# Six small variance operations on VectorE instead of GpSimd, and the last output tile written and stored in two column halves

### What does this kernel compute?

```
x = x + layernorm(attention(layernorm(x)))     # causal, 16 heads of 128, D = 512, 2 x 1024 tokens
x = x + layernorm(ffn(layernorm(x)))
# layernorm(x) = (x - mean) / sqrt(var + 1e-5), over the 512 columns
# ffn: h1 = x w1q', h3 = x w3q', (silu(h1) * h3) w2q', hidden width 1365;
# w1q, w3q and w2q are ternary: each weight is -1, 0 or 1 times the mean absolute value of its matrix
```

### Which lines change?

The addition of eps (and, for k = 2, the multiplication by the squared scale) moves from GpSimd to VectorE, directly behind `bn_aggr`, for all six norms; it needs a wait on VectorE's own semaphore. GpSimd keeps the power. The last operation on output tile 1 is done as two operations on 256 columns each. SP stores the first 256 columns after the first of them, and ACT stores the other 256 columns from its own queue after the second, so that there is a DMA queue which the kernel before doesn't use. SP waits for one store more at the end.

```
@@ sync
             sp.wait_ge(s_fin, 2)
-            sp.dma_start(out[P:ROWS, :], fin[:, 1, :]).then_inc(s_out, 16)
-            sp.wait_ge(s_out, 16 * (1 + HK))
+            sp.dma_start(out[P:ROWS, 0:D // 2], fin[:, 1, 0:D // 2]).then_inc(s_out, 16)
+
+            sp.wait_ge(s_out, 16 * (2 + HK))
@@ gpsimd, rstd_of
-                pool.wait_ge(s_lmv[k], t + 1)
-                if k < 2:
-                    nc.gpsimd.tensor_scalar(l_var[:, col], l_mv[:, 2 * n + 1:2 * n + 2], EPS, None, ALU.add
-                                            ).then_inc(s_leps[k], 1)
-                else:
-                    nc.gpsimd.tensor_scalar(l_var[:, col], l_mv[:, 2 * n + 1:2 * n + 2], squared, EPS, ALU.mult, ALU.add
-                                            ).then_inc(s_leps[k], 1)
                 pool.wait_ge(s_leps[k], t + 1)
@@ scalar, behind all its work
+            act.wait_ge(s_fin, 3)
+            act.dma_start(out[P:ROWS, D // 2:D], fin[:, 1, D // 2:D]).then_inc(s_out, 16)
@@ vector, statistics
                 nc.vector.bn_aggr(l_mv[:, 2 * n:2 * n + 2], l_stats[:, 6 * n:6 * n + 6]).then_inc(s_lmv[k], 1)
+                dve.wait_ge(s_lmv[k], t + 1)
+                if k < 2:
+                    nc.vector.tensor_scalar(l_var[:, n:n + 1], l_mv[:, 2 * n + 1:2 * n + 2], EPS, None, ALU.add
+                                            ).then_inc(s_leps[k], 1)
+                else:
+                    nc.vector.tensor_scalar(l_var[:, n:n + 1], l_mv[:, 2 * n + 1:2 * n + 2], squared, EPS, ALU.mult, ALU.add
+                                            ).then_inc(s_leps[k], 1)
@@ vector, final
-                nc.vector.scalar_tensor_tensor(fin[:, t, :], fin[:, t, :], l_rstd[:, n:n + 1], x1[:, t, :], ALU.mult,
-                                               ALU.add).then_inc(s_fin, 1)
+                for cols in (slice(0, D),) if t == 0 else (slice(0, D // 2), slice(D // 2, D)):
+                    nc.vector.scalar_tensor_tensor(fin[:, t, cols], fin[:, t, cols], l_rstd[:, n:n + 1], x1[:, t, cols],
+                                                   ALU.mult, ALU.add).then_inc(s_fin, 1)
```

### What does the profiler show before the change?

One profiled execution on the slowest core, in us unless ns is written; L12 is line 12 of the kernel. 1 busy time (PEld: TensorE's weight loads), 2 busy tenths in 40 slices (PEclk: granted clock), 3 DMA queues, 4 the chain that ended last, 5 costly groups with the idle time before them and its releaser, 6 DMA issues.

```text
span 357.1 us, 5275 instructions; the slowest of 8 cores (355.6 to 357.1 us)
## 1 busy us (share of the span) xinstructions
PE 346.1 (97%) x1982; PEld 301.5 (84%) x1982; DVE 264.1 (74%) x563; ACT 158.5 (44%) x333; POOL 93.8 (26%) x83
## 2 busy tenths in 40 slices
PE   6999999999999999999999999999999999999993
PEld 5988989888988898889888898898888878978882
DVE  5964496889772677875879678768797768678993
ACT  1484662456362353663432636443526245333320
POOL 3362841244222042412240412242401201211001
PEclk9899999999999999999999999999999999999999
DMA  7977365121762020222130121220200300820001
GB/s 198 304 228 249 92 209 203 59 71 50 220 226 85 2 71 27 80 62 88 60 90 0 29 61 59 89 88 1 51 39 5 85 0 3 266 89 0 2 0 59
DMA packets 9097, 32.13 MB, mean 90 GB/s; under 512 B 1136, under 2 KB 1264, under 8 KB 8304
## 3 DMA queue, kind: packets, MB, share of 16 engines
q1 hardware_dynamic: 9072, 31.79, 28.7%
HBM read 31.26 MB, written 0.52 MB: 89 GB/s over the span
## 4 chain that ended last, share of the span: by engine, by line
PE 90%; DVE 4%; DMA 1%; POOL 1%; ACT 1%; issue 1%; SPq 0%; POOLq 0%; DVEq 0%
PE accum L1108 12%; PE score L1108 12%; PE accum L1134 9%; PE score L1171 9%; PE accum L1120 6%; PE score L1376 4%; PE tp L1237 4%; PE tp L1189 4%; PE accum L1280 3%; PE tp L1280 3%; PE accum L1402 3%; PE accum L1210 2%; PE tp L1239 2%; PE score L1210 2%; PE accum L1149 2%; PE accum L1249 2%
## 5 line engine op out<-in xcount | busy, mean ns | idle before, releaser
L600 POOL TENSOR_TENSOR w_kqo<-raw_kqo,w_kqo 128x512 fp32r<-128x512 f32 x16 | 20.7, 1295 | 145.3 <-ACT w_kqo L677 145.3
L737 ACT ACTIVATE probs<-score,small 128x512 f32<-128x512 f32 x48 | 32.8, 687 | 55.4 <-DVE small L937 39.4
L1108 PE MATMUL score<-tokens,w_kqo 128*128 128x512 f32 x192 | 47.5, 396 | 0.0
L1108 PE MATMUL accum<-tokens,w_kqo 128*128 128x512 f32 x192 | 46.4, 390 | 0.0
L1108 PEld LDWEIGHTS accum<-tokens,w_kqo 128*128 128x128 f32 x192 | 36.0, 188 | 7.8 <-DVE w_kqo L818 0.2
L1108 PEld LDWEIGHTS score<-tokens,w_kqo 128*128 128x128 f32 x192 | 35.1, 188 | 6.9
L590 POOL TENSOR_TENSOR w_kqo<-raw_kqo,w_kqo 128x1024 fp32r<-128x1024 f32 x14 | 33.9, 2420 | 13.5 <-ACT w_kqo L673 13.5
L1171 PE MATMUL score<-keys,qt 128*128 128x512 f32 x144 | 36.5, 396 | 0.3 <-DVE qt L830 0.2
L1134 PE MATMUL accum<-w_v,tokens 128*128 128x512 f32 x144 | 33.5, 391 | 0.0
L1171 PEld LDWEIGHTS score<-keys,qt 128*128 128x128 f32 x144 | 26.2, 188 | 6.7 <-DVE qt L830 0.7
L1134 PEld LDWEIGHTS accum<-w_v,tokens 128*128 128x128 f32 x144 | 26.8, 188 | 5.5
(11 more groups left out here) (163 smaller groups left out, 754.3 us busy)
## 6 DMA issues: line engine op xcount, KB each, us to landing
raw_kqo<-wkqo SPq DMA_DIRECT2D x14, 512.0 KB, 3.6
ternary_f<-w SPq DMA_DIRECT2D x2, 2816.0 KB, 13.3
raw_kqo<-wkqo SPq DMA_DIRECT2D x18, 256.0 KB, 2.7
raw_v<-wv SPq DMA_DIRECT2D x7, 512.0 KB, 3.8
ternary_f<-x SPq DMA_DIRECT2D x8, 256.0 KB, 6.1
ternary_f<-w SPq DMA_DIRECT2D x1, 1536.0 KB, 9.8
tokens_f<-w SPq DMA_DIRECT2D x1, 1536.0 KB, 9.8
ternary_f<-w SPq DMA_DIRECT2D x1, 1280.0 KB, 8.6
```

What stands on the lines that cost most here:

```text
L600: nc.gpsimd.tensor_tensor(w_kqo[:, n % 2, 1, 2 * D:3 * D], raw_kqo[:, 2 * D:3 * D], f32(w_kqo[:, n % 2, 0, 2 * D:3 * D]), ALU.subtract).th ...
L737: nc.scalar.activation(probs[:, PLACES[n]:PLACES[n] + HALF], score[n][:, :], ACT.Exp, bias=negmax[:, t:t + 1], scale=1.0 if n == 1 else -1 ...
L1108: ins = nc.tensor.matmul(bank(op)[:, :], w_kqo[:, head % 2, a, c * E:(c + 1) * E], xnt[:, b, c, half_of(half)], start=(c == 0 and n == 0), ...
```

### How long did it take before?

| | us |
|---|---|
| median of 3 runs | 359.16 (358.34 to 359.54) |
| the profiled execution | 358.91 |
| its span, first to last instruction on the slowest core (core 3) | 357.1 |
| spans of the eight cores | 355.6 to 357.1 |
| granted TensorE clock, mean by core | 0.994 to 0.999 |

### Did it help?

New time over old: 0.9984, so close to no change.

| | before | after |
|---|---|---|
| median, us | 359.04 (22 runs) | 358.25 (22 runs) |
| ratio to before | | 0.9984, 95% interval 0.9976 to 0.9992 |
| the profiled execution, us | 358.91 | 358.25 |
| its span on the slowest core, us | 357.1 | 356.5 |

Two runs of each kernel were disturbed (390 us and more) and are left out of the ratio. The ratio makes 0.57 us, between 0.29 and 0.86: a gain that is real and within 0.3%. The forecast was 358.8 us, 0.36 us faster, in a range of 358.0 to 359.9.

A forecast was written before the change was run, and what follows sets the result against it. PE, busy 97% of the span, was taken to bound the kernel, leaving its waits and the tail to gain from. Terms -0.14 + 0.05 - 0.27 = -0.36 us took the median 359.16 to 358.80 us, range 358.0 to 359.9.

The forecast's parts named there:

- The addition on VectorE, last tile: Last norm: last operation starts at 353.45 instead of 353.59 us, bounds 353.43 to 353.54; gain 0.14 us.
- the case in which GpSimd is about as late: Last norm: GpSimd's power lets the last operation start at 353.43 us, the centring between 353.42 and 353.54.
- Two halves instead of one: Last operation, tile 1: two 256-column operations of 0.44 us, overlapping by 0.08, cost 0.05 us of the gain.
- The rival in which the addition changes nothing at the end: Last tile: delayed centring becomes last input, data complete 0.06 us later, only the smaller store gains; 358.95 us, chance 0.11.
- the forecast's mechanism: Last tile: data complete at 354.25 instead of 354.34 us, 0.09 us earlier.
- The stores: End of kernel: second half's 128 KB store lands 1.83 us after issue, against 2.1 for 256 KB; gain 0.27 us.
- The straight line between 64 and 256 KB: Last store: landings of 1.7 us for 64 KB and 2.1 for 256 KB give 1.83 us for 128 KB.
- The rival that it is slow: ACT's only DMA: a second queue's first use costs setup, slower by over 0.3%; 360.8 us at 2 us extra, chance 0.08.
- the one in which the stores give the gain back: Last store: second half takes as long as the whole or a queue's first load; 359.1 or 359.5 us, chance 0.27.
- The landing of 2.1 us for the second half: Last store: shared DMA engines make it land at 356.38 us, as if whole; gain 0.09 us instead of 0.36.
- The other five additions: Norms before the last: delays end in VectorE's idle time, gains on PE are swallowed; cost 0, at most 0.76 us.
- what the profile after would show: List of expected signs; a new PE wait between 311 and 318 us would prove the prediction wrong.

The follow-up runs named there:

- e7: Changed kernel with the last operation whole, then both 128 KB stores at once from SP and ACT; ratio to the kernel before 0.9999 (0.9989 to 1.0009).
- e8: Changed kernel with the last tile split into 384 and 128 columns; profiled only: data complete at 2.85 us, 2.72 us from there to the span's end.
- e11: Changed kernel with both halves stored by SP and no DMA from ACT; median 357.91 us, ratio to the kernel before 0.9974 (0.9962 to 0.9986).
- e10: The changed kernel measured once more, unaltered; median 358.43 us, ratio to the kernel before 0.9984 (0.9975 to 0.9993).

### Why was the prediction right or wrong?

**The total** was right: -0.36 us forecast, -0.57 (-0.86 to -0.29) measured on the slowest core, -0.43 (0.04) in the mean over cores, -0.34 as the sum of the profiles' parts. But of the three terms of its sum two were wrong by more than half, a fourth was missing, and their errors cancel (+0.07, +0.08, +0.01 and -0.14). That the total came out is luck.

**The addition on VectorE, last tile.** Forecast -0.14, measured -0.07. The prediction named the right successor, the centring, and gave 353.54 as its bound, but took 353.45, the case in which GpSimd is about as late. Two sizes were off. The addition takes 0.21 us instead of 0.15, above the bound of 0.18 too; the centring starts 0.17 us behind the aggregation's end, 0.03 later than the value taken allows (353.45 - 0.04 - 0.81 = 352.60, 0.14 behind it). The larger part is the hand-over: from the centring's end to the last operation the prediction put 0.04 us, the distance of the aggregation and the centring, and the runs show 0.09. The operation of k < 2, with an immediate, takes 0.15 us here, and the one of k = 2 0.21; it has both a second arithmetic step and a scalar from memory, `squared`, and no run tells which of them makes it longer.

**Two halves instead of one.** Forecast +0.05, measured +0.13. Each half takes 0.48 us and the second ends 0.40 us after the first; the slope from 384 to 512 columns gave 0.47 and was the better of the two rows. The prediction took the middle of both rows.

With both terms at their measured values the data are complete 0.06 us later than before. The rival in which the addition changes nothing at the end (358.95, chance 0.11) described the data's side rightly; the forecast's mechanism, an earlier end of the data, did not happen.

**The stores.** Forecast -0.27, measured -0.26 (0.22 from the one pair of profiles). The straight line between 64 and 256 KB gave 1.83 us, the stores landed in 1.8. ACT's queue has no cost of a first use: issue 0.38 us, landing 1.8 us, like SP's. The rival that it is slow is refuted, and so is the one in which the stores give the gain back. The landing of 2.1 us for the second half that the prediction drew from the rule in the Trainium skill (DMA: Bandwidth & Descriptors, Rules for kernel authors) is about what e7 shows when both are issued at once (2.2); 0.4 us apart, it doesn't happen (1.8).

**The other five additions.** Forecast 0, measured -0.14, and this step failed. It looked for what the additions could delay, and there the prediction held: in the changed kernel the first split starts 0.29 us behind the start of the aggregation instead of 0.10, and by the second L972 the delay is gone, 2.29 us behind it in both. It did not ask what the same additions make earlier for tile 0, and argued from a stretch in which PE has no gap, 317.9 to 351.5 us, which begins behind the place. From 309.5 to 317.9 us the kernel before shows PE busy for 8.16 of 8.40 us:

```profile
309.50:317.90 8.40, 8.16 (x60) 7.15 (x59) 7.50 (x20) 2.49 (x8) 1.58 (x4) 1.00 0.55 206
```

A part of these missing 0.24 us was PE at rest before L1290. The sign to look for in "what the profile after would show" was a new wait of PE; what came was one less.

**What stays open.** The two comparisons of the changed kernel both have their middle at 0.57 us, and the parts make 0.34. The mean over cores (0.43) lies between. The difference can be the scatter of the slowest of eight cores, and the experiments don't settle it. Open too is the cause of SP's 0.33 us, and which store of e8 lands last.

### What carries over to other kernels?

A chain of tiny operations between two engines is worth following at every place where it stands, and for what it makes earlier as well as later: a gap of 0.10 us that the chain calls "issue" was a wait, and where the gap is gone PE may still be following the same input. A store at the end of a kernel can be cut in two if the first part leaves while the second is still computed; two parts issued together gain nothing, and the queue of one engine is enough if its issues (0.35 to 0.43 us) fit between the parts. When an operation moves off the slower of two parallel inputs onto the engine of the faster one, the gain is capped by the distance between them less what is moved (here 0.19 less 0.13 us).

### What did the runs show of the hardware?

- VectorE's multiply-and-add on 128x1 values takes 0.21 us with one scalar from memory, the plain addition with an immediate 0.15; GpSimd's take 0.26 and 0.22.
- Two parts of a 0.75 us operation of VectorE that don't depend on each other take 0.88 us together, split 256 and 256 or 384 and 128.
- Two 128 KB stores from two queues at once land 2.2 us after their issue, one of 256 KB after 2.1, two 0.4 us apart after 1.8 each.
- From the last landing to the span's end it is 0.72 us where SP issues one store for the last tile, and 0.40 where it issues two; that is worth 0.28 us in the mean span (e11 against e10). The cause is open.
- PE starts the transposes 0.15 us behind the end of the operation that they read, in kernels in which that end lies 0.32 us apart, and also where the trace shows no wait.
